# A second place for the rotated q and k halves of an attention kernel

**Profiler page.** How to read it: one execution, slowest core, us unless ns; L and a number is a source line. 1 busy time by engine, 2 the same in 40 slices (tenths; PEclk the granted TensorE clock), 3 DMA queues, 4 the chain that set the end, 5 groups by cost and what they waited for, 6 DMA issues and landing times.

```text
span 3261.6 us, 59116 instructions
## 1 busy us (share of the span) xinstructions
PE 3008.8 (92%) x21664; PEld 1157.1 (35%) x21664; DVE 2491.3 (76%) x4214; ACT 1842.8 (57%) x3651; POOL 1586.5 (49%) x1586
## 2 busy tenths in 40 slices
PE   3699999999999999999999999999999999999896
PEld 1324343434343332434333243433424333342222
DVE  4597777777768788777877878777887878878477
ACT  2406565786655555786555555587555555455541
POOL 2303435382516556272654726366472645627355
PEclk8759999999999999999999999999999999999997
DMA  5403030413031120413114031321314122031121
GB/s 209 110 1 73 14 77 14 99 43 73 17 99 38 47 78 27 103 45 84 44 43 104 30 96 34 68 65 32 97 33 118 40 49 67 28 78 46 56 79 61
DMA packets 180875, 205.27 MB, mean 63 GB/s; under 512 B 21460, under 2 KB 137428, under 8 KB 179428
## 3 DMA queue, kind: packets, MB, share of 16 engines
q1 hardware_dynamic: 180584, 201.50, 23.1%
HBM read 114.09 MB, written 36.50 MB: 46 GB/s over the span
## 4 chain that ended last, share of the span: by engine, by line
PE 41%; issue 20%; DVE 13%; POOL 11%; POOLq 7%; ACT 3%; DVEq 2%; DMA 2%; SPq 1%; ACTq 1%
PE ring L1171 8%; PE ps_out L1221 8%; DVE mpart L911 8%; PE ps_scores L1207 7%; POOL psum L538 5%; PE ps_scores L1145 5%; PE ps_den L1238 4%; PE ps_den L1244 3%; POOL psum L537 3%; PE ring L1193 2%; PE ps_scores L1157 2%; POOLq L573 2%; POOLq L511 2%; POOLq L565 1%; ACT prob L739 1%
## 5 line engine op out<-in xcount | busy, mean ns | idle before, releaser
L739 ACT ACTIVATE prob<-ps_scores 128x512 f32<-128x512 f32 (+3 forms) x2560 | 1251.8, 537 | 950.1 <-PE ps_scores L1210 457.6
L911 DVE TENSOR_REDUCE mpart<-ring 128x1 f32<-128x512 f32 (+3 forms) x2560 | 1406.3, 599 | 356.6 <-PE ring L1171 191.0
L1171 PE MATMUL ring<-qk 96*128 96x512 f16 (+3 forms) x2560 | 875.0, 364 | 64.6 <-DVE mpart L911 46.7
L1207 PE MATMUL ps_scores<-qk 98*128 98x512 f16 (+3 forms) x2560 | 861.9, 350 | 44.4 <-ACT prob L739 36.2
L537 POOL TENSOR_TENSOR psum<-prob 128x512 f32<-128x512 f32 x360 | 480.6, 1335 | 387.2 <-ACT prob L739 305.7
L1221 PE MATMUL ps_out<-prob,v 128*32 128x512 f32 (+3 forms) x5120 | 602.0, 542 | 0.0
L1171 PEld LDWEIGHTS ring<-qk 96*128 96x128 f16 x2560 | 235.5, 98 | 857.6 <-DVE mpart L911 590.2
L538 POOL TENSOR_TENSOR psum<-prob 128x512 f32<-128x512 f32 x360 | 480.4, 1334 | 0.0
L1207 PEld LDWEIGHTS ps_scores<-qk 98*128 98x128 f16 x2560 | 245.8, 98 | 362.7 <-ACT prob L739 227.1
L1145 PE MATMUL ps_scores<-hT,wg 128*128 128x512 f16 x1536 | 346.1, 382 | 4.6 <-POOL hT L528 3.5
L556 POOL TENSOR_TENSOR xs<-xs,bc 128x512 f32<-128x512 f32 x60 | 81.0, 1350 | 432.0 <-DMA xs<-in_L_attn_x_dram 430.7
(11 more groups left out here) (128 smaller groups left out, 2581.9 us busy)
## 6 DMA issues: line engine op xcount, KB each, us to landing
qk<-half SPq DMA_DIRECT2D x384, 128.0 KB, 3.5
turn<-in_rope_dram SPq DMA_DIRECT2D x64, 512.0 KB, 4.6
xs<-in_L_attn_x_dram SPq DMA_DIRECT2D x124, 256.0 KB, 2.8
attn_out_T<-ot SPq DMA_DIRECT2D x63, 256.0 KB, 2.2
otin<-attn_out_T SPq DMA_DIRECT2D x30, 512.0 KB, 4.5
out_dram<-x SPq DMA_DIRECT2D x60, 256.0 KB, 2.1
wg<-w_qkv_halves SPq DMA_DIRECT2D x16, 768.0 KB, 5.1
qk<-in_L_wmod_dram SPq DMA_DIRECT2D x1, 6144.0 KB, 26.8
```

Source lines behind the costliest of these rows:

```text
L739: act.activation(prob[:, s % 3, p, h % 2, 0:w], ps_scores[(HG * s + h) % NBK][:, 0:w], ACT.Exp, scale=SCALE).then_inc(exp_done, 1)
L911: dve.tensor_reduce(mpart[:, h, qt, kc:kc + 1], ring[use % NBK][:, 0:w], AX.X, ALU.max).then_inc(ring_free, 1)
L1171: mm = pe.matmul(ring[use % NBK][:, 0:w], qk[0:R, G % 2, 0, h, qt * P:(qt + 1) * P], qk[0:R, G % 2, 1, h, kc * QC:kc * QC + w], start=True ...
L1207: mm = pe.matmul(ps_scores[k % NBK][:, 0:w], qk[0:RM, par, 1, h, kt * P:(kt + 1) * P], qk[0:RM, par, 0, h, cq * QC + q0:(cq + 1) * QC], st ...
```

**Timings so far.**

- runs: 3266.17, 3267.95, 3269.23 us; median 3267.95
- the profiled execution: 3263.36 us, span 3261.6 us
- TensorE busy: 3008.8 us (92%)
- VectorE busy: 2491.3 us (76%)
- ScalarE busy: 1842.8 us (57%)
- GpSimd busy: 1586.5 us (49%)
- chain that ended last, largest shares: TensorE 41%, issue 20%, VectorE 13%, GpSimd 11%
- mean granted TensorE clock: 0.969
- transfers `qk<-half`: 384 of 128 KB, median 3.5 us from issue to landing

**Reference program.**

```python
mod = (silu(c) @ wmod).reshape(4, 6, 1, 512)              # sa, ca, ga, sb, cb, gb; |ga|, |gb| at least 0.25
h = layernorm(x) * (1 + ca) + sa
q, k, v = split(h @ W_qkv + b_qkv)                         # 16 heads of 32
q, k = rope(q), rope(k)
att = softmax(where(causal, q @ k.T / sqrt(32), -1e9))
x = x + ga * ((att @ v) @ W_proj + b_proj)
h = layernorm(x) * (1 + cb) + sb
x = x + gb * L0_ffn_ref(h, ...)
```

**Change tried.** For even chunks the halves are written to a part of the third probability buffer, `prob[:, 2]`, read as float16, and for odd chunks to `half` as before. The semaphore of the stacking transfers becomes two for each of q and k, one for even and one for odd chunks, so `high` waits for the transfers of two chunks earlier. At chunk 0, `high` also waits until the attention of the group before has finished reading the probability buffers. At step 2 of the attention, the first exponential also waits for the transfers of the even chunks.

```diff
--- before.py
+++ after.py
@@ -203,6 +203,13 @@
         end_x = psum2[:].rearrange("p a h q -> p (a h) q")
         end_wk, end_x1 = (prob[:].rearrange("p a b h q -> p (a b h) q")[:, TPC * i:TPC * (i + 1), :] for i in range(2))
 
+        spare_half = prob[:, 2].rearrange("p b h q -> p (b h q)").bitcast(F16)[:, 0:4 * QC].rearrange(
+            "p (k a q) -> p k a q", k=2, a=2)
+
+        def halves(c):
+
+            return spare_half if c % 2 == 0 else half
+
         def tail_buffers(b, t):
 
             if isinstance(b, int) and b == B - 1 and t >= NT - TPC:
@@ -239,7 +246,7 @@
             sem(n) for n in ("qk_mm", "v_mm", "x_evac", "v_evac", "turned", "hi_done", "lo_done"))
 
         turn_ld = [sem(f"turn_ld{i}") for i in range(2)]
-        stack_dma = [sem(f"stack_dma{i}") for i in range(2)]
+        stack_dma = [[sem(f"stack_dma{i}_{j}") for j in range(2)] for i in range(2)]
 
         ring_full, ring_free = sem("ring_full"), sem("ring_free")
         max_split, max_turned, max_rows, max_dma = (
@@ -356,7 +363,7 @@
                 sp.wait_ge(lo_done, j + 1)
                 for r, a in enumerate((0, 0, 1) if kind == 0 else (0, 1, 0)):
                     sp.dma_start(qk[r * HS:(r + 1) * HS, G % 2, kind, :, c * QC:(c + 1) * QC],
-                                 half[:, kind, a, :]).then_inc(stack_dma[kind], 16)
+                                 halves(c)[:, kind, a, :]).then_inc(stack_dma[kind][c % 2], 16)
 
             def qkv(G, before, row_load, tail_load):
                 for c in range(NC_):
@@ -685,8 +692,11 @@
                 j = job(G, c, kind)
                 act.wait_ge(turned, j + 1)
 
-                act.wait_ge(stack_dma[kind], 48 * (NC_ * G + c))
-                act.copy(half[:, kind, 0, :], xr[:, j % 2, :]).then_inc(hi_done, 1)
+                act.wait_ge(stack_dma[kind][c % 2], 48 * (NC_ // 2 * G + c // 2))
+                if c == 0:
+                    act.wait_ge(prob_used, wait_value(NS * (G - 1)))
+                    act.wait_ge(pair_sum, wait_value(2 * NP * (G - 1)))
+                act.copy(halves(c)[:, kind, 0, :], xr[:, j % 2, :]).then_inc(hi_done, 1)
 
             def qkv(G, g, before):
                 for c in range(NC_):
@@ -731,6 +741,9 @@
                             act.wait_ge(scores_done, HG * S + h + 1)
 
                             act.wait_ge(prob_used, wait_value(S - 2 if s >= 3 else NS * G))
+                            if s == 2 and h == 0 and nxt:
+                                for kind in range(2):
+                                    act.wait_ge(stack_dma[kind][0], 48 * NC_ // 2 * (G + 2))
                             if s < 3:
                                 act.wait_ge(pair_sum, wait_value(2 * NP * G))
                             elif nxt and (s - 3 in PAIRS or s - 4 in PAIRS):
@@ -882,7 +895,7 @@
             def low(G, c, kind):
                 j = job(G, c, kind)
                 dve.wait_ge(hi_done, j + 1)
-                dve.tensor_tensor(half[:, kind, 1, :], xr[:, j % 2, :], half[:, kind, 0, :], ALU.subtract).then_inc(lo_done, 1)
+                dve.tensor_tensor(halves(c)[:, kind, 1, :], xr[:, j % 2, :], halves(c)[:, kind, 0, :], ALU.subtract).then_inc(lo_done, 1)
 
             def leave_v(G, c):
                 dve.wait_ge(v_mm, NC_ * G + c + 1)
@@ -1166,7 +1179,7 @@
                 diag = kc == qt // TPC
                 if kc == 0 and h == 0 and qt % TPC == 0:
                     for kind in range(2):
-                        pe.wait_ge(stack_dma[kind], 48 * (NC_ * G + qt // TPC + 1))
+                        pe.wait_ge(stack_dma[kind][qt // TPC % 2], 48 * (NC_ // 2 * G + qt // TPC // 2 + 1))
                 bank_free(use)
                 mm = pe.matmul(ring[use % NBK][:, 0:w], qk[0:R, G % 2, 0, h, qt * P:(qt + 1) * P],
                                qk[0:R, G % 2, 1, h, kc * QC:kc * QC + w], start=True, stop=not diag)
```

**Effect.** The changed kernel took 3255.67 us in the median of 20 runs (3248.30 to 3262.57), the kernel before 3268.33 us in as many (3256.95 to 3272.80). The two medians lie 12.7 us apart. One of the twelve runs of the last experiment's kernel was slow (14072 us at a mean granted clock of 0.187) and is left out of its ratio and of its mean clock. The profiled execution has a span of 3255.3 us, 6.3 us under that of before.

A forecast was written before the change was run, and what follows sets the result against it. TensorE, busy 92% of the span, was taken as the bound. Eviction waits 4.8 us, exponentials 1 us and clock perhaps 1 us were summed as about 6.5 us off 3267.95, giving 3261.5 us, range 3252 to 3269.

The forecast's parts named there:

- ScalarE's 95.7 us of waits for the stacking transfers are nearly all slack: Before the rotated half, ScalarE waits 66 times for the previous chunk's stacking transfers; little of the 95.7 us reaches TensorE.
- the gain lies in the stages with row loads: In a stage also loading modulation rows, transfers are late: ScalarE waits 4.36 and 2.94 us, TensorE loses 1.32 us between.
- 4.8 us of TensorE's waits for the eviction of q and k would go: TensorE's waits for ScalarE's eviction, 3.7 us ahead of the scores and 1.1 us ahead of the projections, all go.
- exponentials behind the delayed roundings would bring 1 us: Of 36.2 us that scores wait for exponentials, an estimated 1 us goes, those just behind the delayed halves.
- the clock would give back 1 us: Perhaps 1 us in all from the granted clock, as it is not sure that the short idle causes the loss.
- the stretch that was read, at 0.96: The 54 us after the late-transfer stage: granted clock 0.96 where the kernel mostly has 1.0, a loss up to 2 us.
- the new wait at step 2 would eat the gain: Exponentials held for chunk 2's late transfers, or transfers crowding: 0.5 us in each of 15 stages, near 3270; no separate chance.

The follow-up runs named there:

- the last experiment's kernel: Kernel before with its one buffer, only the last rounding of k's chunk 3 moved one step later, behind step 1's second exponential: 3264.24 us, ratio 0.9992.

**Why the gain was forecast rightly in direction and place, and too small.**

The forecast was 6.5 us less (its terms, 4.8, 1 and 1 us, add up to 6.8), in a range that reached to 16 less; the kernel took 10.5 us less (8.2 to 13.1). Its total came nearer than its terms, because one was too large by 2.8 us and another too small by 4.4 us; that part is luck.

**Main cause.** In three of the sixteen passes a 1.5 MB load of modulation rows and the loads for the tail stand among the stacking transfers. The rounding of the last chunk, which ScalarE does between the first exponentials, then waited 2.9 to 3.8 us for the transfers of the chunk before. In two of the three TensorE waited 2.45 and 2.28 us for the exponentials behind it, and in all three the granted clock stood at half for 6.8 us. The second place takes that wait away. With it in those three stages alone the kernel took 9.5 us less, in the thirteen others alone 0.3 us more (0.9989 to 1.0013); with only chunk 2 moved, which frees the last rounding, 8.5 us less; with one buffer and the row load left out 11.1 us less. TensorE's waits for the exponentials fell from 36.2 to 30.8 us in the changed kernel, and to 30.3 us with only chunk 2 moved.

**That ScalarE's 95.7 us of waits for the stacking transfers are nearly all slack: right.** The changed kernel has none of them and gained 10.5 us. With the second place in the thirteen other stages alone they fell to 26.1 us for no gain in time, though at a mean granted clock of 0.9663 against 0.9677, so a few microseconds may hide there. The Trainium skill's main page, "Trainium Kernel Development and Optimization", section "Best Practices", says to double-buffer so that transfers overlap with compute. Three stages agree with it here, and thirteen measured no difference.

**That the gain lies in the stages with row loads: right,** as above. With the 1.5 MB load left out, the last rounding of such a stage came 37.4 us behind its start and not 40.3. The Trainium skill's page "Trainium Kernel Development and Optimization", section "Key Constraints", says that transfers issued from different queues run on the same 16 DMA engines and interleave. All transfers of this kernel are issued by one queue, so no run here shows that.

**That 4.8 us of TensorE's waits for the eviction of q and k would go: too large.** Only 2.0 us went (3.7 to 2.8 us, and 1.1 us to none). Chunk 1 no longer waits, but the rotary table then comes late: VectorE's waits for it grew from 5.0 to 17.5 us. With only chunk 0 moved the kernel gained 1.6 us, not distinct from none.

**That exponentials behind the delayed roundings would bring 1 us: too small, and the main miss.** TensorE's waits for them fell by 5.4 us (36.2 to 30.8). The forecast took its price from one of the three passes, where the rounding waited 2.94 us and TensorE, already at half clock, shows no wait for the exponentials; in the two others TensorE lost 2.28 and 2.45 us there.

**That the clock would give back 1 us: not contradicted.** The mean granted clock was 0.9675 in 56 runs of the kernel before and 0.9681 in 20 of the changed one, at half speed at most 2.0 us, with an interval from none to 4.2. In the three passes of one execution of each the time at half clock fell from 20.4 to 10.2 us, but elsewhere it rose from 183.6 to 197.4. The reading behind the estimate was short, though: the stretch that was read, at 0.96, began 2.8 us into the 6.8 us at half clock, and the other two passes with a row load had as much.

So the sum put its weight on the wrong term: 4.8 + 1 + 1 us by the forecast, about 2.0 + 5.4 by the two traces and at most 2 by the clock of the runs, 9.4 of 10.5 us. It is rough, as one execution differs from another: TensorE's waits for the row maxima, for instance, are 2.2 us longer in the changed kernel's trace and 1.4 us shorter with only chunk 2 moved.

**That the new wait at step 2 would eat the gain: it did not.** ScalarE shows no wait for these transfers in the changed kernel. The last rounding follows the exponentials at once in the changed kernel, and the passes outside the three differ by less than 1 us except where the clock differs.

**Still open.** Whether the clock falls because of this idle time was not tried by itself. With the row load left out it was full in all three places, and the mean of the runs rose by 0.0020, at half speed up to 6.4 of that kernel's 11.1 us; TensorE's waits for the exponentials were as before over that kernel (36.1 us) and those for the eviction gone. The changed kernel still showed 3.4 us at half clock in each of the three. So late transfers cost time either as TensorE's idle time or as clock, and how they divide is not settled. Putting the last rounding one step later in the one-buffer kernel gave 2.6 us with an interval from a gain of 6.2 us to a loss of 1.3. It shortened TensorE's waits for the exponentials as far as the changed kernel did (to 29.8 us), and left VectorE waiting ahead of the row maxima. So these waits alone do not give the time; what keeps the loss in that kernel is not known.

**What to carry to other kernels.**

A wait of an off-path engine is worth what stands behind it in that engine's stream, not its length: here 95.7 us of waits held 10.5 us, nearly all of it (9.5 us) in three places where one stood in front of work that TensorE needed at once. Look at each pass that has an extra load, for all of its repetitions, before taking the mean of a group for its price. When one wait is removed, look for the next transfer on the same path; a place for chunk 0 alone moved the wait to the rotary table (VectorE's waits for it grew from 5.0 to 17.3 us). And a clock that recovers in the place one looks at is not yet a gain: add up the whole execution, and compare the mean clock of many runs.

**What was not expected of the hardware.**

In the kernel before, 6.8 us at half clock stood in each of the three passes with row loads. In two of them TensorE had waited three times, with work between: 1.31, 1.10 and 2.45 us within 8.8 us, and 1.07, 1.10 and 2.28 us within 8.4 us; the clock fell in the third wait. In the other it fell in the second of two waits, of 1.32 and 1.10 us. In the changed kernel the waits were 1.35 and 1.10 us in one pass and 0.7 and 1.1 us in the two others, and each had 3.4 us at half clock. With only chunk 2 moved, two passes with waits of 1.31 and 1.10 us and of 1.20 and 1.10 us had none, and the third, with 1.35 and 0.99 us, had 6.8 us. So the clock falls behind waits none of which is longer than 2.45 us, and about the same waits do not bring the same loss each time. One profile of a kernel can be several microseconds off its median for that alone (the two profiled executions differ by 6.3 us in their spans, the runs by 10.5).
